# An attention kernel's first projection: new order of casts, weight parts and key exchange

## The edit

Ahead of the first period, the order of work on all engines is changed:

- Odd pieces of the first image's low parts go to VectorE (first_lo), even ones stay on GpSimd; q0 and k1 wait for each piece by itself, and no longer for four together.
- ScalarE and VectorE take the high and low weight parts in another order: each large low part (weights_lo 3, 4, 5) comes later, the first behind GpSimd's low parts of the keys, the last behind the first two maxima.
- The first chunks rotate over three banks of `turned`; the last one, v1, goes to the bank of `att_acc`, is multiplied after the first two score tiles, and is drained and split in the first period.
- The keys are exchanged by halves, the first as soon as k0 is split. Behind the first period both halves are issued in one place, as before.
- The split of the value bias moves from ahead of the first maximum to step 12 (period 6).
- The chunks of period 0 and later wait for the weight parts they need, one by one.

```diff
@@ -116,3 +116,4 @@
         if j < 0:
-            return chunk_at(b - 1, j + PERIODS) if b else None
+            return chunk_at(b - 1, j + PERIODS) if b else BEFORE[-1]
         chunk = DENSE[j]
...
@@ -276,3 +279,3 @@
-            return scores[:, 1, 0:HALF] if i >= 2 and i % 2 == 0 else dense_bank(-1)
+            return turned[:, (i - 2) % 3, :] if 2 <= i < FIRST_DENSE - 1 else att_acc[:, :]
@@ -346,2 +349,4 @@
                         pe.wait_ge(w_ready, 3)
+                    if is_batch(b, 0) and pair == 1 and part == 0:
+                        pe.wait_ge(w_ready, len(W_PARTS))
                     for s in range(4):
@@ -383,9 +388,12 @@
-                        pe.wait_ge(xn_lo, 8 * b + 8 + 4 * (part + 1))
+                        if not is_batch(b, -1):
+                            pe.wait_ge(xn_lo, 8 * b + 4 * (part + 1))
                     if is_batch(b, -1) and part == 0:
                         pe.wait_ge(w_ready, 1 if kind == "q" else 2)
-                    if is_batch(b, 0) and pair == 1 and (kind, part) == ("q", 0):
-                        pe.wait_ge(w_ready, len(W_PARTS))
+                    if is_batch(b, 0) and pair == 1 and part == 0:
+                        pe.wait_ge(w_ready, 4 if kind == "q" else 5)
                     o = (0 if kind == "q" else C) + h * P
                     for c in range(CT):
+                        if is_batch(b, -1) and (kind, part) in (("q", 0), ("k", 1)):
+                            pe.wait_ge(xn_first[c % 2], 2 * part + c // 2 + 1)
                         last = split_product(bank, lambda i: w_qkv[:, i, c, o:o + P],
@@ -461,3 +469,3 @@
                 if J == 0:
-                    pe.wait_ge(*drained(-1, BEFORE[-1]))
+                    pe.wait_ge(*drained(-1, BEFORE[-2]))
                 elif chunk_at(b, j - 1):
...
@@ -500,7 +508,9 @@
             pe.wait_ge(const_ready, 1)
-            for i, chunk in enumerate(BEFORE):
-                if i:
-                    pe.wait_ge(*drained(-1, BEFORE[max(i - 2, 0)]))
+            dense_chunk(-1, BEFORE[0], first_bank(0))
+            pe.wait_ge(*drained(-1, BEFORE[0]))
+            dense_chunk(-1, BEFORE[1], first_bank(1))
+            for i, chunk in list(enumerate(BEFORE))[2:-1]:
+                if i >= 5:
+                    pe.wait_ge(*drained(-1, BEFORE[i - 3]))
                 dense_chunk(-1, chunk, first_bank(i))
-            pe.wait_ge(*drained(-1, BEFORE[-2]))
             pe.wait_ge(q_swapped[0], 32)
@@ -509,2 +519,5 @@
             score_tile(1)
+            pe.wait_ge(*drained(-1, BEFORE[1]))
+            dense_chunk(-1, BEFORE[-1], first_bank(FIRST_DENSE - 1))
             in_order(period)
@@ -604,2 +617,4 @@
                 turned_hi(J, 0, 1)
...
+                if J == 0:
+                    drain_dense(-1, FIRST_DENSE, BEFORE[-1], first_bank(FIRST_DENSE - 1))
                 if scored:
@@ -631,12 +646,24 @@
...
             nc.scalar.mul(qb_scaled[:, :], qkvb_sb[:, 0:CT], ATT_SCALE).then_inc(bias_ready, 1)
-            for n in range(2 * CT):
-                normal_hi(-1, n)
-                if n in (1, 3, 5):
-                    weights_hi(n // 2)
+            def drain_first(i):
+                drain_dense(-1, i + 1, BEFORE[i], first_bank(i))
+            normal_hi(-1, 0)
+            weights_hi(0)
+            normal_hi(-1, 1)
+            normal_hi(-1, 2)
+            weights_hi(1)
+            normal_hi(-1, 3)
+            normal_hi(-1, 4)
             act.wait_ge(bias_ready, 1)
-            for i, chunk in enumerate(BEFORE):
-                drain_dense(-1, i + 1, chunk, first_bank(i))
-                if 2 <= i < 5:
-                    weights_hi(i + 1)
+            drain_first(2)
+            for n in (5, 6, 7):
+                normal_hi(-1, n)
+            drain_first(3)
+            weights_hi(2)
+            drain_first(4)
+            weights_hi(3)
+            weights_hi(4)
+            drain_first(5)
+            weights_hi(5)
+            drain_first(6)
             exp_tile(0, 0)
...
@@ -780,2 +807,14 @@
+            def split_v_bias():
+                bias = qkvb_sb[:, 2 * CT:3 * CT]
+                nc.vector.tensor_copy(v_bias[:, 0, :], bias).then_inc(v_bias_split, 1)
+                dve.wait_ge(v_bias_split, 1)
+                nc.vector.tensor_tensor(v_bias[:, 1, :], bias, v_bias[:, 0, :], ALU.subtract).then_inc(v_bias_split, 1)
...
@@ -803,2 +842,4 @@
                         gn_affine(b)
+                if first and t == 12:
+                    split_v_bias()
                 if first and t == 10:
...
@@ -845,16 +880,32 @@
             gn_affine(-1)
-            for n in range(2 * CT):
+            def first_lo(n):
+                c, at = n % CT, slice(n // CT * HALF, (n // CT + 1) * HALF)
+                dve.wait_ge(xn_hi, n + 1)
+                nc.vector.tensor_tensor(xn[:, 1, c, at], x_of(-1, n), xn[:, 0, c, at], ALU.subtract)\
+                    .then_inc(xn_first[1], 1)
+            for n in (0, 1, 2):
+                normalise(-1, n)
+            weights_lo(0)
+            first_lo(1)
+            normalise(-1, 3)
+            weights_lo(1)
+            first_lo(3)
+            for n in (4, 5, 6, 7):
                 normalise(-1, n)
-                if n in (3, 5, 7):
-                    weights_lo(n // 2 - 1)
-            for i, chunk in enumerate(BEFORE[2:]):
-                qkv_split_hi(-1, chunk)
-                if i < 3:
-                    weights_lo(i + 3)
-            bias = qkvb_sb[:, 2 * CT:3 * CT]
-            nc.vector.tensor_copy(v_bias[:, 0, :], bias).then_inc(v_bias_split, 1)
-            dve.wait_ge(v_bias_split, 1)
-            nc.vector.tensor_tensor(v_bias[:, 1, :], bias, v_bias[:, 0, :], ALU.subtract).then_inc(v_bias_split, 1)
+            qkv_split_hi(-1, BEFORE[2])
+            first_lo(5)
+            first_lo(7)
+            qkv_split_hi(-1, BEFORE[3])
+            weights_lo(2)
+            qkv_split_hi(-1, BEFORE[4])
+            dve.wait_ge(qkv_lo, 3)
+            weights_lo(3)
+            qkv_split_hi(-1, BEFORE[5])
+            weights_lo(4)
+            qkv_split_hi(-1, BEFORE[6])
             max_tile(0, 0)
             max_tile(0, 1)
+            weights_lo(5)
             in_order(period)
...
@@ -891,3 +942,3 @@
                 nc.gpsimd.tensor_tensor(xn[:, 1, c, at], x_of(b, n), xn[:, 0, c, at], ALU.subtract)\
-                    .then_inc(xn_lo, 1)
+                    .then_inc(xn_first[0] if is_batch(b, -1) else xn_lo, 1)
...
@@ -954,5 +1005,5 @@
             invert_std(-1)
-            for n in range(2 * CT):
+            for n in (0, 2, 4, 6):
                 xn_split_lo(-1, n)
-            for chunk in BEFORE[2:]:
+            for chunk in BEFORE[2:-1]:
                 qkv_split_lo(-1, chunk)
...
@@ -998,8 +1049,8 @@
-            def swap_k(b, pair):
-                sp.wait_ge(qkv_lo, 24 * b + 6 * pair + QKV.index(("k", 1)) + 1)
-                for head in range(2):
-                    rows, others = (slice(h * HD, (h + 1) * HD) for h in (head, 1 - head))
-                    keys = slice((1 - head) * HALF, (2 - head) * HALF)
-                    sp.dma_start(k_swap[others, pair % 2, :, :], k_nat[rows, pair % 2, :, keys]).then_inc(k_swapped, 16)
+            def swap_k(b, pair, part):
+                sp.wait_ge(qkv_lo, 24 * b + 6 * pair + QKV.index(("k", part)) + 1)
+                rows, others = (slice(h * HD, (h + 1) * HD) for h in (1 - part, part))
+                sp.dma_start(k_swap[others, pair % 2, :, :], k_nat[rows, pair % 2, :, part * HALF:(part + 1) * HALF])\
+                    .then_inc(k_swapped, 16)
...
@@ -1092,3 +1144,4 @@
             swap_q(-1, 4, 0)
-            swap_k(-1, 4)
+            swap_k(-1, 4, 0)
+            swap_k(-1, 4, 1)
             swap_q(-1, 4, 1)
```

More of the change, by code:

```diff
@@ L224, in attention_block @@
         xn_lo = sem("xn_lo")
+        xn_first = [sem("xn_first0"), sem("xn_first1")]
         dense_done = sem("dense_done")
@@ L631, in _ @@
             nc.scalar.mul(qb_scaled[:, :], qkvb_sb[:, 0:CT], ATT_SCALE).then_inc(bias_ready, 1)
-            for n in range(2 * CT):
-                normal_hi(-1, n)
-                if n in (1, 3, 5):
-                    weights_hi(n // 2)
-            act.wait_ge(bias_ready, 1)
-            for i, chunk in enumerate(BEFORE):
-                drain_dense(-1, i + 1, chunk, first_bank(i))
-                if 2 <= i < 5:
-                    weights_hi(i + 1)
+            def drain_first(i):
[7 more added lines that the diff above has]
+            normal_hi(-1, 4)
+            act.wait_ge(bias_ready, 1)
+            drain_first(2)
+            for n in (5, 6, 7):
+                normal_hi(-1, n)
+            drain_first(3)
[6 more added lines that the diff above has]
+            drain_first(6)
             exp_tile(0, 0)
@@ L779, in fold_bias, with weights_lo @@
                                                ALU.mult, ALU.add).then_inc(bias_folded, 1)
+            def split_v_bias():
[3 more added lines that the diff above has]
```

(12 more changed lines are left out.)

## The program it belongs to

```python
B, C, H, W = (16, 512, 32, 32); hd = 64
xn = ((xg - mean) * rsqrt(var + EPS)) * norm_g + norm_b        # 32 groups
qkv = einsum('oc,bcs->bos', qkv_w, xn) + qkv_b
w = softmax(einsum('bhct,bhcs->bhts', q * scale, k * scale))   # scale = hd ** -0.25
a = einsum('bhts,bhcs->bhct', w, v).reshape(b, c, s)
h = einsum('oc,bcs->bos', proj_w, a) + proj_b
return xf + h
```

## Baseline

| what | value |
|---|---|
| time, median of 3 runs | 3455.87 us (3455.03 to 3456.06) |
| profiled execution, its own time | 3453.3 us |
| its span in the trace | 3451.6 us |
| TensorE matmuls busy (PE) | 3407.8 us, 99% of the span |
| VectorE (DVE) busy | 2954.4 us, 86% |
| ScalarE (ACT) busy | 2659.3 us, 77% |
| GpSimd (POOL) busy | 932.4 us, 27% |
| chain of waits that ended last | PE 98%, DVE 1% |

### Profiler output for the unedited kernel

How to read it: one execution, slowest core, us unless ns; L and a number is a source line. 1 busy time by engine, 2 the same in 40 slices (tenths; PEclk the granted TensorE clock), 3 DMA queues, 4 the chain that set the end, 5 groups by cost and what they waited for, 6 DMA issues and landing times.

```text
span 3451.6 us, 93574 instructions
## 1 busy us (share of the span) xinstructions
PE 3407.8 (99%) x39536; PEld 1968.5 (57%) x39536; DVE 2954.4 (86%) x4433; ACT 2659.3 (77%) x4747; POOL 932.4 (27%) x796
## 2 busy tenths in 40 slices
PE   6999999999999999999999999999999999999999
PEld 3655556555565555555555555555555555555564
DVE  8888888888888888888888888888888888888886
ACT  5787877878778787777877778777787777878776
POOL 3222322323223232222323223232232322323222
PEclk9999999999999999999999999999999999999999
DMA  3122221222212223122221212222122221222112
GB/s 120 35 57 73 70 84 34 78 76 69 84 36 87 66 66 90 38 81 63 68 88 50 83 50 70 87 59 82 45 81 72 62 88 38 78 75 69 50 32 93
DMA packets 218658, 235.20 MB, mean 68 GB/s; under 512 B 27776, under 2 KB 153728, under 8 KB 218240
## 3 DMA queue, kind: packets, MB, share of 16 engines
q1 hardware_dynamic: 218240, 229.22, 23.0%
HBM read 136.33 MB, written 34.08 MB: 49 GB/s over the span
## 4 chain that ended last, share of the span: by engine, by line
PE 98%; DVE 1%; ACT 0%; POOL 0%; DMA 0%; issue 0%; SPq 0%; DVEq 0%
PE turned L324 40%; PE scores L405 22%; PE att_acc L414 21%; PE turned L426 14%; PE scores L324 1%; DVE neg_max L704 0%; DVE pT L712 0%; DMA pT<-x 0%; POOL xn L891 0%; PE scores L335 0%; ACT probs L578 0%; ACT pT L589 0%; DVE x_in L761 0%; DVE stats L668 0%; DVE w_proj L806 0%
## 5 line engine op out<-in xcount | busy, mean ns | idle before, releaser
L704 DVE TENSOR_REDUCE neg_max<-scores 128x1 f32<-128x1024 f32 x1024 | 1251.1, 1222 | 463.1 <-PE scores L405 454.6
L589 ACT ACTIVATE pT<-turned 128x512 f16<-128x512 f32 x2048 | 1111.2, 594 | 480.3 <-PE turned L426 475.8
L712 DVE TENSOR_TENSOR pT<-turned,pT 128x512 f16<-128x512 f32 x2048 | 1308.1, 680 | 2.6 <-ACT pT L589 2.5
L578 ACT ACTIVATE probs<-scores,neg_max 128x1024 f32<-128x1024 f32 x1024 | 1145.1, 1118 | 8.9 <-DVE neg_max L704 7.0
L405 PE MATMUL scores<-k_nat,q_nat 64*128 64x512 f16 x3072 | 838.5, 380 | 3.3 <-ACT probs L578 2.8
L405 PE MATMUL scores<-k_swap,q_swap 64*128 64x512 f16 x3072 | 838.4, 380 | 0.1
L426 PEld LDWEIGHTS turned<-ident,probs 64*128 64x128 f32 x16384 | 670.5, 139 | 219.1 <-DVE pT L712 19.5
L414 PE MATMUL att_acc<-pT,v_sb 128*64 128x512 f16 x6144 | 761.9, 383 | 0.6 <-DVE att L723 0.6
L324 PE MATMUL turned<-xn,w_qkv 128*128 128x512 f16 x3048 | 702.0, 380 | 0.0
L426 PE MATMUL turned<-ident,probs 64*128 64x64 f32 x16384 | 673.8, 222 | 14.6 <-DVE pT L712 14.4
L324 PEld LDWEIGHTS turned<-xn,w_qkv 128*128 128x128 f16 x3048 | 277.7, 98 | 317.5 <-issue 0.2
(11 more groups left out here) (80 smaller groups left out, 1615.9 us busy)
## 6 DMA issues: line engine op xcount, KB each, us to landing
x_in<-x SPq DMA_DIRECT2D x240, 256.0 KB, 3.4
q_swap<-q_nat SPq DMA_DIRECT2D x256, 128.0 KB, 2.3
recip_rows<-recip_dram SPq DMA_DIRECT2D x256, 128.0 KB, 3.1
resid<-x SPq DMA_DIRECT2D x128, 256.0 KB, 3.7
out<-out_sb SPq DMA_DIRECT2D x120, 256.0 KB, 2.2
k_swap<-k_nat SPq DMA_DIRECT2D x128, 128.0 KB, 2.3
recip_dram<-recip_turned SPq DMA_DIRECT2D x512, 1.0 KB
att<-att_spare SPq DMA_DIRECT2D x32, 256.0 KB, 3.1
```

The lines of the kernel that those rows point to most:

```text
L578: nc.scalar.activation(probs[:, t % 2, :], scores[:, t % 2, :], ACT.Exp, bias=neg_max[:, t % 4:t % 4 + 1], accum_out=row_sum[:, t // 8 % 2 ...
L589: nc.scalar.activation(pT[:, half % 2, 0, :, tile, q0:q0 + HD], turned_bank(J, bank).rearrange("p (s q) -> p s q", q=HD), ACT.Copy)\
L704: nc.vector.tensor_reduce(neg_max[:, t % 4:t % 4 + 1], scores[:, t % 2, :], AX.X, ALU.max, negate=True).then_inc(max_ready, 1)
L712: nc.vector.tensor_tensor(part[1], turned_bank(J, bank).rearrange("p (s q) -> p s q", q=HD), part[0], ALU.subtract).then_inc(pT_lo, 1)
```

## Timing with the edit

About level: a run takes 0.17% less time than it did.

Over 19 runs of each kernel the median is 3448.77 us after and 3454.08 us before. The ratio is 0.9983, with a 95% interval from 0.9977 to 0.9990: 0.17% faster, 5.3 us between the medians. The three runs known ahead of the prediction (3455.87 us) lay high: all 19 of before span 3452.99 to 3456.76 us.

What follows compares the result with a forecast made beforehand. TensorE was taken as saturated from 100 us on, so only the path up to there counts: -5.3 us at the second pair of score tiles + 0.4 on VectorE = -4.9 us (-0.14%), predicted 3450.9 us, range 3448.6 to 3453.6.

Steps and rivals of the forecast that it cites:

- A change within 0.2%: Whole kernel: the time stays within 0.2% of before, chance 0.81; faster by over 0.2% had 0.16, slower 0.03.
- q0 near 18 us: Start-up on TensorE: q0 starts near 18 us with some gaps, where before TensorE sat idle until 21.45.
- q0's end near 23.5: Start-up on TensorE: q0 ends near 23.5 us, 2.9 earlier than before.
- the end of k1's split at 31.8: Start-up on GpSimd: without large weight parts in its way, k1 is split by about 31.8 us, 5.1 earlier.
- v1 in the idle time behind the tiles: Behind the first two score tiles: v1, 2.84 us, fills TensorE's idle time and stays off the path.
- the gain carried to the end: After the start-up: the sum of -4.9 us is carried unchanged to the end, TensorE never resting from 100 us on.
- The step that failed: what sets the first softmax: Ahead of the second pair: the path runs through the key exchange and first tile; the last large weight part queues behind the maxima.
- the first tile at 34.9: First score tile: starts at about 34.9 us, the same 3.1 us as before behind k1's split and exchange.
- the second pair at 39.0: Second pair of score tiles: starts near 39.0 us instead of 44.35, 5.3 us earlier.
- The term that was too large: VectorE-bound stretch from the second pair to 87 us: part of the value split and the bias add some 0.4 us.
- The block between VectorE and GpSimd: Last key split before: GpSimd takes 2.60 us because a large VectorE weight part runs against it.

## Afterwards

### Why the prediction came near, and where it was wrong

**Main cause.** The time ahead of the second pair of score tiles is 5.1 us shorter (44.35 to 39.21 us), and the rest of the program, in which TensorE hardly rests, keeps that; the medians differ by 5.3 us. It comes in two parts. Up to the drain of k1 the changed kernel is 2.7 us ahead (28.93 against 31.66), because TensorE's first products wait for single pieces and VectorE makes every other low part: q0 starts at 18.07 us and not at 21.45. From that drain to the second pair it gains 2.4 us more (10.28 against 12.69 us): GpSimd's low part of the keys is no longer blocked (1.16 us in place of 2.60), and v1 and the value bias no longer stand ahead of the first maximum. Put back alone in the changed kernel, the large weight parts ahead of the keys' splits made this piece 3.9 us longer and v1 ahead of the tiles 1.6 us longer.

With the low parts of the first image all back on GpSimd, waited for four at a time, and all else as changed, the time was 3454.07 us, that of the kernel before (3454.08). This does not make the early start the whole gain. In that kernel ScalarE's later casts stood behind the late drain of q0, k1's drain came at 34.65 us, 3.0 us later than even in the kernel before, and the gain behind it only paid for that. So the new order needs the early start; what the early start would give alone was not tried.

In the kernel before, the first maximum waited for neither the keys nor the first tile but for v1, its drain, its split, and the value bias's split (1.14 us). That is why the late weight parts alone, put into the kernel before, gave nothing: the keys went out 3.2 us earlier, the first maximum stayed 10.18 us behind k1's drain, and the time was 3453.84 us, a ratio of 0.9999. With the large weight parts early in the changed kernel it took 3452.33 us, with v1 early 3449.60, with the exchange in one piece 3451.16 (the changed kernel: 3448.77). These losses overlap and don't add up. The value bias was not moved by itself in any run, so its own share stays open.

**Size and direction.** The forecast was 4.9 us less, -0.14%; measured were 5.3 us between the medians and a ratio of 0.9983 (0.9977 to 0.9990). A change within 0.2% was called the likeliest, and the middle of the interval lies there; but the interval excludes "no change", so this is a small and clear gain. The absolute time, 3450.9 us, was 2.1 us too high, 1.8 of it because it started from three runs with a median of 3455.87 where 19 gave 3454.08.

**The steps that held.** q0 near 18 us (18.07), q0's end near 23.5 (its drain starts at 23.75), the end of k1's split at 31.8 (31.69), v1 in the idle time behind the tiles, and the gain carried to the end. k1 itself ended at 28.9 instead of 28.3, and its split took 2.8 us from there and not 3.5.

**The step that failed: what sets the first softmax.** The prediction went from the exchange to the first tile, and from the tile to the second pair, and let VectorE's queue pass. It put the first tile at 34.9 and the second pair at 39.0, 4.1 us apart. Measured were 34.33 and 39.21, 4.9 us apart. The first maximum, at 36.71, did not wait for the tile, whose matmuls were done by 35.2, but for VectorE's queue: the large low weight parts 3 and 4 (1.76 and 1.75 us) and two casts. The chain of waits of the changed kernel holds no score tile between k1's split and the maximum. With part 4 moved behind the first two maxima the first maximum came at 34.79 (1.4 us sooner behind k1's drain), the second pair at 37.93 (0.75 us sooner), and the time was 3447.48 us. The same reading was wrong for the kernel before: there too VectorE took the maximum 1.0 us after the tile was done, behind v1's split and the value bias.

That the second pair came out near 39.0 is in part luck: two errors cancelled. The way from k1's split to the tile was 2.6 us and not 3.1, because the first half of the keys had been sent ahead, and VectorE's queue took that back.

**The term that was too large.** 0.4 us were charged for the value split and the bias in the VectorE-bound stretch. The lead fell from 5.14 us at the first exponential to 4.94 at the 18th: 0.2 us. In period 0 VectorE still waited 0.65 us for TensorE (1.53 before), so the split went into idle time.

**What it left out: the clock.** The prediction treated idle time of TensorE as worth its own length. In four traces it was worth more. With both halves of the keys exchanged together TensorE was idle for 2.46 and 2.15 us ahead of the first tile (two traces of the same kernel), and its granted clock then fell to 0.50 (1.2 GHz). Counted from k1's drain, the first maximum was 1.4 and 0.8 us late and the second pair 3.2 and 2.9, so 1.8 and 2.1 us were lost behind the maximum. With the weight parts early, behind 3.24 us, the same: 2.1 us lost at the first maximum, 3.9 at the second pair. With the exchange together and v1 early it fell behind the first softmax's wait of 2.31 us. Sending the first half of the keys ahead is thus worth 2.3 us by the medians (3451.02 and 3451.16 against 3448.77): it keeps the idle time ahead of the first tile at 0.16 us. The Trainium skill, "TensorE: Matmul & The Clock Gate", part 1, has the array's clock at half rate when it is cold, with two levels only; the traces agree as to the levels (0.50 and 1.00).

The length of the idle time does not decide by itself. The clock stayed at 1.00 behind 2.85 us in the kernel before, 2.54 with v1 early, 2.41 with the low parts on GpSimd (ahead of k1's products) and 3.37 with the weight parts late in the kernel before, which is longer than the 3.24 us behind which it fell. What decides stays open. Falls of the clock that VectorE hides cost nothing: in the stretch that VectorE bounds, the mean was 0.96 before and 0.91 after, and the lead shrank by 0.2 us.

**The block between VectorE and GpSimd** was read rightly. GpSimd's low part of the keys takes 1.16 us alone and 2.60 beside a large weight part; with the weight parts put back it was 2.60 again and the split ended at 34.83. The Trainium skill, "SBUF — State Buffer", section "SBUF: two separate sides", calls the port pair of the two engines an exclusive lock, held for a whole instruction; the trace agrees in both directions, as VectorE's cast beside GpSimd's split takes 1.38 us and 0.42 alone. In the changed kernel this still costs: part 4 (33.73) and GpSimd's low part of q1 (33.90, 2.60 us) run against each other, and v0's cast behind them takes 1.38 us on the path. With part 4 behind the maxima it took 0.57.

### What to carry to other kernels

Before a change to a start-up is priced, follow every chain up to the first operation of the steady state, above all the queue of each engine that works in order, and ask which of them the steady state really waits for: shortening the keys' chain alone gave nothing here (a ratio of 0.9999), because the first maximum stood behind v1 and the value bias; the whole change gave 5.3 us. An experiment that undoes one part can create an order that never existed: with the low parts back on GpSimd k1 was later than in either kernel. Cut such a trace at a point that both kernels share, and compare the pieces. An operation that is "behind" another engine's work can stand ahead of the next thing its own engine must do. Idle time of TensorE ahead of matmuls on the path can cost its own length and about 2 us more for the clock (1.8 and 2.1 us here), so an early half of a transfer, or a chunk that can wait, is worth putting there.

### What the runs showed of the hardware

- Idle time of TensorE of nearly the same length was followed by either level of the clock: by 0.50 behind 2.15, 2.31, 2.46 and 3.24 us, by 1.00 behind 2.41, 2.54, 2.85 and 3.37 us.
- The second of two key copies issued back to back landed 3.8 to 4.1 us after its issue in all four traces in which both were issued at the end of k1's split, as VectorE began a large weight part, and 2.3 us in the kernel before, where VectorE was at casts. With the second half issued by itself beside a large part, it was 2.3 to 2.5 us. The cause is open: that VectorE's part starts then is all that was seen to differ.
- The first matmuls of each kernel run at half rate (in the kernel before, twelve of 128x512 in 4.99 us, the next twelve in 2.59 us) while the granted clock of that stretch is given as 1.00. The column can't be taken as the clock there; the spacing of the matmuls can.
- That slow phase varied by up to 0.7 us between traces of the same first instructions: from the second piece of q0 to the end of k1 TensorE took 9.28, 8.97, 8.69 and 8.59 us. An effect below that size can't be read from one pair of traces by absolute times.
